# Quantised cross-attention on eight cores: rows of a tile ordered by head, then query

### Which function is being tuned?

```python
q = (x @ Wq + bq).reshape(1, B * N, H, hd)
kv = (cond @ Wkv + bkv).reshape(1, -1, 2, H, hd)
k, v = kv[:, :, 0], kv[:, :, 1]
q = _fq_sym(q / sqrt(hd), axis=-1)      # a scale for each query and head
k = _fq_sym(k, axis=-1)                 # a scale for each key and head
v = _fq_sym(v, axis=tokens)             # a scale for each head and dimension
attn = softmax(einsum('bhqd,bhkd->bhqk', q, k))
attn = _fq_unsigned(attn, axis=-1)
out = einsum('bhqk,bhkd->bhqd', attn, v)
return out.reshape(B, N, C) @ Wp + bp
```

### Which lines change?

Within a tile the 112 rows are ordered by head, then query, in place of query, then head. Whatever is laid out by rows follows: the columns of `q_block`, the copies of the key scales, the table of rows of one head, and the sum over heads at the end of a tile. The query scales are transposed on TensorE and copied by VectorE before they are stored, in two DMAs in place of one, and SyncE issues the stores two steps of the side work later.

```diff
+QB = QT
@@ stage_queries
-        beside.upto("sync", sp, at(3))
-        sp.wait_ge(sig["q_scaled"].sem, sig["q_scaled"].at(1))
-        sp.dma_start(dram["q_scales"].rearrange("a s h -> s a h"), sc[:, :].rearrange("s (a h) -> s a h", h=HH)).then_inc(sig["q_stored"].sem, 16)
-        sp.wait_ge(sig["q_stored"].sem, sig["q_stored"].at(16))
-        sp.dma_start(by_tile[:, :], dram["q_scales"].rearrange("a s h -> (a s h)").rearrange("(n p) -> n p", p=TR))\
+        beside.upto("sync", sp, at(5))
+        sp.wait_ge(sig["q_sc_out"].sem, sig["q_sc_out"].at(1))
+        for a in range(HALVES):
+            sp.dma_start(dram["q_scales"][a].rearrange("(b h q) -> h b q", h=HH, q=QB),
+                         scT[a * HH:(a + 1) * HH, :].rearrange("h (b q) -> h b q", q=QB)).then_inc(sig["q_stored"].sem, 16)
+        sp.wait_ge(sig["q_stored"].sem, sig["q_stored"].at(32))
+        sp.dma_start(by_tile[:, :], dram["q_scales"].rearrange("a (n p) -> (a n) p", p=TR))\
...
         beside.upto("tensor", pe, at(3))
+        pe.wait_ge(sig["q_scaled"].sem, sig["q_scaled"].at(1))
+        pe.transpose(core.ps[0:H2, 0, D:D + S], sc[:, :], core.ident[0:S, 0:S]).then_inc(sig["q_sc_turned"].sem, 1)
...
         beside.upto("vector", dve, at(4))
+        dve.wait_ge(sig["q_sc_turned"].sem, sig["q_sc_turned"].at(1))
+        dve.tensor_copy(scT[:, :], core.ps[0:H2, 0, D:D + S]).then_inc(sig["q_sc_out"].sem, 1)
...
-            dve.tensor_tensor(core.q_block[:, k, :, :], spread(pt[:, k, :], 2, HH), spread(own[:, :], 1, S), ALU.mult)\
+            dve.tensor_tensor(core.q_block[:, k, :].rearrange("p (b h q) -> p b h q", h=HH, q=QB),
+                              spread(pt[:, k, :].rearrange("p (b q) -> p b q", q=QB), 2, HH),
+                              spread(spread(own[:, :], 2, QB), 1, S // QB), ALU.mult)\
@@ Keys.sync, load_scales (first half)
-            sp.dma_start(core.key_scale[0:TR, at], spread(dram["scales"][0:HH, at], 0, QT))\
+            sp.dma_start(core.key_scale[0:TR, at], spread(dram["scales"][0:HH, at], 1, QB))\
@@ stage_quantised_attention
-        out, out_q = sb("out", [128, QT, HH], F32), sb("out_q", [128, QT], F32)
+        out, out_q = sb("out", [128, HH, QT], F32), sb("out_q", [128, QT], F32)
...
-                sp.dma_start(core.key_scale[0:TR, at], spread(dram["scales"][HH:H2, at], 0, QT)).then_inc(other_loaded[u % 4], 16)
+                sp.dma_start(core.key_scale[0:TR, at], spread(dram["scales"][HH:H2, at], 1, QB)).then_inc(other_loaded[u % 4], 16)
...
-                                     core.q_block[:, half, q0:q0 + QT, :].rearrange("p q h -> p (q h)"),
+                                     core.q_block[:, half, q0 * HH:(q0 + QT) * HH],
...
-                dve.tensor_reduce(out_q[:, :], out[:, :, :], AX.X, ALU.add).then_inc(sem["qa_own_sum"], 1)
+                dve.tensor_reduce(out_q[:, :], out[:, :, :].rearrange("p h q -> p q h"), AX.X, ALU.add).then_inc(sem["qa_own_sum"], 1)
```

More of the change, by code:

```diff
@@ L706, in stage_queries @@
     h_ready = core.h_ready
-    sig = use(core, {"q_loaded": 48, "q_lnb": 1, "q_made": 1, "q_scaled": 1, "q_stored": 16, "q_ready": 1, "q_turned": 1,
+    sig = use(core, {"q_loaded": 48, "q_lnb": 1, "q_made": 1, "q_scaled": 1, "q_stored": 32, "q_ready": 1, "q_turned": 1, "q_sc_turned": 1, "q_sc_out": 1,
                      "q_placed": 2, "q_rows": 16, "q_rows_turned": 1, "q_neg": 1})
@@ L711, in stage_queries @@
     q, am, sc, rs = core.q_tok, *core.q_columns
-    own, by_tile = core.q_own, core.q_by_tile
+    own, by_tile, scT = core.q_own, core.q_by_tile, core.q_scT
     ps = core.ps[0:S, 0, :]
@@ L1371, in own_products @@
                     dve.wait_ge(sem["qa_own_sum"], i)
-                dve.tensor_tensor(out[:, :, :].rearrange("p q h -> p (q h)"), pv[:, i % 2, 0:TR], zb[:, :], ALU.mult)\
+                dve.tensor_tensor(out[:, :, :].rearrange("p h q -> p (h q)"), pv[:, i % 2, 0:TR], zb[:, :], ALU.mult)\
                    .then_inc(sem["qa_own"], 1)
@@ L2165, in open_queries @@
     core.q_columns = [sb(n, [S, H2]) for n in ("am", "sc", "rs")]
+    core.q_scT = sb("scT", [H2, S])
     core.q_own, core.q_by_tile = sb("own", [128, HH]), sb("by_tile", [NTILE, TR])
@@ L2212, in build @@
         dram["scales"] = nc.dram_tensor("scales_dram", (H2, KEYS), F32, kind="Internal").ap()
-        dram["q_scales"] = nc.dram_tensor("q_scales_dram", (HALVES, S, HH), F32, kind="Internal").ap()
+        dram["q_scales"] = nc.dram_tensor("q_scales_dram", (HALVES, S * HH), F32, kind="Internal").ap()
         core.w, core.rw, core.slots = {}, {}, {}
@@ L2238, in build @@
             core.lnb = sb(middle, "log_255_step", [128, 1])
-            core.q_block = sb(middle, "q_block", [128, KC, S, HH], BF16)
+            core.q_block = sb(middle, "q_block", [128, KC, S * HH], BF16)
             core.q_scale, core.q_minus = (sb(middle, n, [TR, NTILE]) for n in ("q_scale", "q_minus"))
@@ L2300, in layouts @@
     d["own_head"] = f(np.repeat(np.eye(HH, dtype=np.float32), HD2, axis=0))
-    d["same_head"] = f(np.tile(np.repeat(np.eye(HH, dtype=np.float32), HD2, axis=1), (QT, 1)))
+    d["same_head"] = f(np.repeat(np.repeat(np.eye(HH, dtype=np.float32), HD2, axis=1), QB, axis=0))
     def rows(w):
```

### What did one profiled run look like?

How to read it: one execution, slowest core, us unless ns; L and a number is a source line. 1 busy time by engine, 2 the same in 40 slices (tenths; PEclk the granted TensorE clock), 3 DMA queues, 4 the chain that set the end, 5 groups by cost and what they waited for, 6 DMA issues and landing times. The chain is left out here.

```text
span 608.4 us, 9983 instructions; the slowest of 8 cores (599.6 to 608.4 us)
## 1 busy us (share of the span) xinstructions
PE 509.0 (84%) x3570; PEld 355.2 (58%) x3570; DVE 435.4 (72%) x873; ACT 297.7 (49%) x529; POOL 188.6 (31%) x105
## 2 busy tenths in 40 slices
PE   2899889899979799377889688887789985899877
PEld 1366546566657577224666466666567632788744
DVE  3468866877689699687989759886558565778233
ACT  1234343432334344307888848988526465443212
POOL 0324524422445655269100466000122335000000
PEclk9899899989999899756999969998879996799989
DMA  8955444979556676788309993300240100890000
GB/s 230 312 195 158 116 116 114 270 249 309 180 143 180 200 204 174 194 217 223 103 3 229 231 258 112 146 2 2 59 162 1 69 1 1 249 359 1 0 2 5
DMA packets 66380, 87.89 MB, mean 144 GB/s; under 512 B 5656, under 2 KB 54175, under 8 KB 66076
## 3 DMA queue, kind: packets, MB, share of 16 engines
q1 hardware_dynamic: 66332, 87.26, 49.3%
HBM read 71.06 MB, written 16.19 MB: 143 GB/s over the span
## 5 line engine op out<-in xcount | busy, mean ns | idle before, releaser
L1079 PE MATMUL kv_ps<-kv_wp,kv_cp 128*125 128x512 f32 x576 | 154.7, 416 | 12.5 <-DVE kv_cp L925 11.7
L1079 PEld LDWEIGHTS kv_ps<-kv_wp,kv_cp 128*125 128x125 f32 x576 | 106.3, 193 | 41.8 <-issue 16.2
L1328 DVE CUSTOM_DVE_ANT_0 qa_t<-qa_ps,key_scale 112x1024 f32<-112x1024 f32 x96 | 112.1, 1191 | 17.1 <-PE qa_ps L1232 16.9
L1417 ACT ACTIVATE qa_r<-qa_t,qa_bias,q_scale 112x2048 f16<-112x2048 f32 (+1 forms) x48 | 98.3, 2048 | 0.2
L982 POOL TENSOR_TENSOR kv_cp<-kv_ct,kv_cp 128x1000 fp32r<-128x1000 f32 x23 | 54.3, 2360 | 95.8 <-ACT kv_cp L1011 95.8
L939 DVE TENSOR_TENSOR kv_kv<-kv_ps,kv_bias 125x512 f32<-125x512 f32 x96 | 64.6, 676 | 21.4 <-PE kv_ps L1079 19.6
L1215 POOL TENSOR_TENSOR qa_vh<-place,v_over 128x1536 f16<-128x1536 f32 (+1 forms) x16 | 53.1, 3353 | 67.8 <-PE qa_pv_ps L1258 52.5
L1244 PEld LDWEIGHTS qa_pt<-qa_ident_h,qa_r 112*128 112x128 f16 x752 | 46.8, 103 | 46.8 <-ACT qa_r L1417 30.5
L1244 PE MATMUL qa_pt<-qa_ident_h,qa_r 112*128 112x112 f16 x752 | 56.4, 221 | 20.8 <-ACT qa_r L1417 13.6
L1232 PE MATMUL qa_ps<-key_int,q_block 128*112 128x512 bf16 x192 | 66.4, 434 | 7.9 <-DMA key_scale<-scales_dram 4.6
L990 POOL TENSOR_TENSOR kv_k<-kv_kv,kv_rs 125x1024 f16<-125x1024 f32 x24 | 47.5, 1979 | 41.3 <-DVE kv_rs L962 41.3
(11 more groups left out here) (335 smaller groups left out, 789.1 us busy)
## 6 DMA issues: line engine op xcount, KB each, us to landing
kv_ct<-in_ctxT SPq DMA_DIRECT2D x24, 500.0 KB, 7.0
v_dram<-kv_kv SPq DMA_DIRECT2D x24, 448.0 KB
place<-v_dram SPq DMA_DIRECT2D x14, 768.0 KB, 5.9
key_scale<-in_L1w SPq DMA_DIRECT2D x4, 1536.0 KB, 12.2
key_scale<-scales_dram SPq DMA_DIRECT2D x12, 437.5 KB
key_scale<-scales_dram SPq DMA_DIRECT2D x11, 448.0 KB
place<-in_L1w SPq DMA_DIRECT2D x2, 1536.0 KB, 17.6
place<-in_L3w SPq DMA_DIRECT2D x2, 1536.0 KB, 16.7
```

Source lines behind the costliest of these rows:

```text
L1079: last = pe.matmul(self.ps[0:CH, m % KV_BANKS, :], self.cp[:, q % 2, x, k, c * CH:(c + 1) * CH], self.wp[:, y, k, :], start=((k, x, y) == ...
L1328: dve.tensor_tensor_reduce(out=t[:, piece % TSLOTS, at:at + m], in0=ps[:, n % 2, 0:m], in1=core.key_scale[0:TR, u * UNIT:u * UNIT + m], sc ...
L1417: act.activation(r[:, piece % RSLOTS, 0:m], t[:, piece % TSLOTS, 0:m], ACT.Exp, bias=bias[:, i % 2:i % 2 + 1], scale=core.q_scale[:, i:i + ...
```

### How fast was the old version?

| | |
|---|---|
| time, median of 3 runs | 607.74 us (604.75 to 611.38) |
| the profiled execution, time | 610.21 us |
| its span on the slowest core | 608.4 us |
| spans of the 8 cores | 599.6 to 608.4 us |
| granted clock, mean of a core | 0.921 to 0.943 |
| PE, DVE, ACT, POOL busy | 84%, 72%, 49%, 31% of the span |
| moved by DMA | 87.89 MB, mean 144 GB/s |

### What was expected?

The prediction took the scale load to set the end of the second half's first tile. It added 8.5 us for that load, 9 us with the query path, giving 617 us, range 605 to 629; slower by over 1% had 0.59.

### Faster or slower?

The kernel now needs 1.2% more time.

The changed kernel takes 614.11 us (median of 9 runs, 613.0 to 619.1) where the kernel before takes 607.74 us in the runs beside it: a ratio of 1.0117, 95% interval 1.0077 to 1.0157. The profiled execution took 613.5 us, its span on the slowest core, core 3, is 611.5 us. Some executions are slow, with one die at a lower granted clock: the medians here are of all executions, the ratios and the means of core spans leave the slow ones out.

A forecast was written before the change was run, and what follows sets the result against it.

The forecast's parts named there:

- that tile as the place: First tile of the second half: 26.8 us against 18.6 us, its extra 8.2 us being waits for keys and scales.
- Engines by the outermost count: Scale load: the outermost dimension sets the engines, 14 before and 8 after; the busiest carries 48 KB, then 72 KB.
- The rate of an engine: Second half's loads: at the present rate 4.8 us a unit, 19 us later; at the faster rate 3.3 us; 8.5 us taken.
- The reason given for a faster engine: Scale load: 14 engines read one row at once, 8 different ones; as whole brake, 608 us (within 1%: 0.32).
- the predicted 9 us: Whole kernel: 8.5 us for the second half's scale load, 9 us with the query path, so 617 us.
- the term that was priced: Second half's scale load on fewer engines: 8.5 us, about half of the 19 us at an engine's present rate.
- The query scales: Early stage: one more transpose, small copy and second store; most of a later start hidden, 0.5 us allowed.

### Why was the prediction right in its direction, and what it had wrong?

**The main cause.** The change made the kernel 1.2% slower because the loads that copy the key scales to the rows of their heads have 8 entries outermost in their source where they had 14, and so, by the busy shares below, run on fewer DMA engines. They hold up the first tile of the second half, whose scales come in unit by unit while it computes: 26.0 us on the mean of the cores before, 28.8 after. Put into the kernel before with nothing else, the two loads (one for each half) gave a ratio of 1.0123 (1.0042 to 1.0204); put back in the changed kernel, they left 1.0010 (0.9982 to 1.0037).

**Where it acts.** The prediction named that tile as the place, since the loads set its pace already before (26.8 us against 18.6 us for an ordinary tile on the profiled core), and every later tile follows it. That held: the other tiles changed by less than 0.1 us.

**Engines by the outermost count.** No row of the kernel before showed it; the prediction supposed it. The runs bear it out: over all cores, the mean busy share of the DMA engines from 325 to 340 us is 0.94 to 0.97 in the four kernels with 14 outermost, 0.64 to 0.74 in the three with 8 and 0.38 to 0.41 with 4, at the same bytes a load. Where the copies stand, and whether two outermost entries read the same row, made no such difference. If the loads ran on 14, 8 and 4 engines and the busiest of them never paused, the bytes alone would give shares of 0.92, 0.61 and 0.34, an estimate from the two loads of a unit. The Trainium skill, "DMA: Bandwidth & Descriptors", section "Why a DMA increments its semaphore by 16 and not by 1", says that a DMA runs on the largest number of engines, up to 16, that divides the slowest dimensions of both source and destination; by that rule it would be 14, 8 and 4 here, and the shares agree in order and roughly in size.

**The rate of an engine.** This is the step that was off. The prediction had 19 us for an engine that keeps its rate and next to nothing for one that speeds up, and took about half, 8.5 us. The interval of the loads rose only from 3.26 to 3.40 us on the mean of the cores, close to the 3.3 us of the faster engine, and the tile by 2.8 us. By the supposed numbers of engines the busiest one thus went from 48 KB in 3.26 us, 15 GB/s, to 72 KB in 3.40 us, 22 GB/s, and with 4 outermost to 128 KB in 5.38 us, 24 GB/s. These rates are estimates from bytes and intervals. So an engine can carry more than it did with 14 outermost, and 8 engines made up for most of the missing six; 4 could not.

**The reason given for a faster engine.** The prediction offered that 14 engines read the same row at once and 8 would each read their own. That is at most a small part of it. With 14 outermost the tile takes 25.2 us when each reads its own row, and 25.4 to 26.0 us when they share them; with 8 outermost, 29.4 us when they share and 28.8 us when they do not. On the mean of the core spans own rows for the second half's loads were worth 0.9 us with 14 outermost (603.0 against 603.9 us). What does hold the loads to some 230 GB/s with 14 outermost was not tried and stays open.

**From the tile to the time.** The median rose by 6.4 us, more than the tile. The mean of the eight core spans, over many executions, shows where more of it comes from. It is 601.9 us in the kernel before (27 executions, taken beside the experiments) and 607.6 us in the changed kernel (9), 5.7 us more. With the second half's loads put back it is 603.9 us, and with those of both halves 602.3 us. So the second half's loads are worth some 4 us, near the growth of their tile (25.2 to 26.0 us in four traced kernels with 14 outermost, 28.8 to 29.4 us in three with 8). The changed kernel was measured at another time than the rest, which gives 3.7 us; with the second half's loads as 8 copies of the same rows, measured together with the rest, the mean is 608.3 us, which gives 4.4. The first half's loads seem to be worth 1.6 us (0.7 to 2.6), and the 0.4 us left are not clear of noise. The change rewrites the first half's loads too, and the prediction gave them no term. Where they cost their part, the traces, one execution of each kernel, do not show. The slowest core lies 5.2 us above the mean of the eight in both kernels, so the cores are not spread wider. That 6.4 us came so near to the predicted 9 us is therefore partly luck: the term that was priced, 8.5 us, measured about half of that, and one that was not priced came on top.

**The query scales.** The prediction allowed 0.5 us for their detour through a transpose, a copy and a second store. Their load by tiles went out 0.7 us later and was still 6.1 us ahead of its transpose, on the mean of the cores. With both scale loads put back, the kernel that keeps the detour and the new order of the rows could not be told from the kernel before (ratio 1.0010, 0.9982 to 1.0037). So neither costs anything that these runs can show.

### What carries over to other kernels?

When an access pattern is reordered, look at the outermost dimension of each DMA that follows it: here a broadcast read as 8 x 14 in place of 14 x 8 moved the same bytes with a DMA share of 0.67 in place of 0.95, at nearly the same GB/s. Price such a load from the rate that an engine reaches when few carry it, not from the present rate of all of them. Give every load that the change rewrites a term of its own, those that seem hidden too. Where a single trace is too noisy, compare the mean of the core spans over many executions.

### What was not expected of the hardware?

Fewer engines carried the bytes almost as fast: on the mean of the eight cores 225 GB/s with 8 entries outermost (share 0.67) where 14 moved 233 GB/s (share 0.95), and 135 GB/s with 4 (share 0.39). A share of 0.95 was therefore no sign that these engines were at their own limit: with 14 outermost they were busy, yet by the supposed numbers of engines the busiest carried 15 GB/s where with 4 it carried 24.
